# Edge tokens, mixer and sign-weight MLP in one kernel: row blocks for the first image, a new warm-up of TensorE, and a new order at four places

## The chip, the cores and the metric

The kernel runs on one core of a Trainium2 chip. The metric is the device time of one execution in microseconds (us). Before the change it is 346.78 us, the median of three runs (346.44 to 347.16).

## The reference, cut to what matters

Eight images (3 x 256 x 256) are turned to gray, two 3 x 3 convolutions with absolute values give 256 edge tokens of 256 features per image, and 77 text tokens are put behind them: S = 333 tokens. Then come a mixer with a scan, and an MLP whose weights are plus or minus one.

```python
gray  = einsum('bchw,c->bhw', x, GRAY)
edge  = abs(conv(gray, scharr)).sum(channels) / 2     # 256 tokens of 256 features
h     = concat([edge, txt])                           # 333 tokens
n     = layernorm(h)
# the mixer, on a second layernorm of n, its result added to n
mixed = conv1d(layernorm(n) * ln_g + ln_b, mix_w) + mix_b
u, x_state = tanh(mixed @ Wi + bi), tanh(mixed @ Wsin + bsin)
decay, select, g = (sigmoid(mixed @ W + b) for W, b in (Wd, bd), (Wsel, bsel), (Wg, bg))
state_t = decay_t * state_(t-1) + (1 - decay_t) * x_state_t          # over the 333 tokens
out   = (g * (select * states @ Wso + bso) + (1 - g) * u) @ Wout + bout
h     = h + n + out
# the MLP: 256 -> 1024 -> 1024 -> 256, each weight +1 or -1, relu between
h     = h + mlp(layernorm(h))
```

## The kernel before, in words

Five engines each run a program written by hand, and semaphores tie them. The order of the text is the order on the engine: nothing is scheduled anew. Image `b` passes the MLP in step `b`; in the same step image `b + 1` passes the mixer and image `b + 2` becomes tokens, so that steps 0 to 7 of the MLP follow a start in which image 0 goes through tokens and mixer alone.

**TensorE (PE).** A step holds `layer1` (quarters q = 0 to 3), `layer2` (q = 0 to 3) with the mixer's products between the quarters, and `layer3`. Every product of the MLP is made twice, with a high and a low half of the activations in 16 bits (L1169, L1170). At the end of a step stand `layer3(b, early)` (24 matmuls, L1222), `layer3_text` (16 matmuls for the text tile, L1233), the six transposes of `norm2` (L1057), `layer3(b, late)` (8 matmuls) and `text_to_tokens` (two transposes of `textT`, L1241); then the next step's `layer1` begins with 8 matmuls on `x2h` and `x2l` (L1178). Its second quarter writes the PSUM tile `psQ1`, in which layer 3's result stands, and so waits until `finish` on VectorE has read it (semaphore `fin`).

**ScalarE (ACT)** takes the high half of every result (`h0_high`, `h1_high`, L501; `x2_high`, L497), **VectorE (DVE)** the low half (`h0_low`, `h1_low`, L823; `x2_low`, L817). For the text tile ACT copies one half (`text_low_half`, L468, tile `textL`) and DVE adds the other (`sum_text`, L835, tile `textT`). DVE also makes gray images (`gray_green` L643, `gray_blue` L647), the 16 tap operations of an image's convolutions (`edges`, L663), and the mixer's convolution (`mix_taps`, two features of three operations, L741, L743, L746). Layer 2 may use its last two rows of weights only when `h0_low(b, 3)` is done (semaphore `r0l_ok`).

**The start.** Image 0 is loaded as three colours of 256 KB. ACT and DVE build six band matrices (L571, L671, L674), then gray; PE convolves the rows of a block of 128 with the band matrices (`conv_rows`, L1082), and the row at the seam of the two blocks comes by a small DMA and its own matmul (`conv_seam`, L1085). While image 0 is loaded PE multiplies the identity matrix by itself (`keep_busy`, L1079). ACT takes absolute values (L451), DVE adds them to tokens (`tokens_first`, L680), and a normalization follows, whose reciprocal root is on GpSimd (POOL). Step 0 has its own order on ACT and DVE (`first_step`), since the loop's steps do not fit it.

**SyncE (SP)** issues nearly all DMAs in order: per step six that shift gray rows, the next image, the text, and the stores.

## Time and profile before

| | us |
|---|---|
| median of three runs | 346.78 |
| lowest and highest | 346.44, 347.16 |
| the profiled execution, own time | 347.7 |
| its span, first to last instruction | 345.9 |

| engine | busy us | share |
|---|---|---|
| PE matmul | 337.2 | 97% |
| DVE | 269.6 | 78% |
| ACT | 153.4 | 44% |
| POOL | 27.4 | 8% |

1.8 us of the profiled execution's own time lie outside the span, and its time stands 0.9 us over the median. The granted clock is read as 1.00 over the span; at the start the durations of the matmuls tell more. All times below are counted from the span's start.

### The profile page before, as it was taken

Reading aid. Unit: us, or ns where it says so; the run is one execution under the profiler, and the core shown is the slowest. Engines: PE = TensorE matmul, PEld = TensorE weight load, DVE = VectorE, ACT = ScalarE, POOL = GpSimd, SP = SyncE. Lnnn points to the kernel's source line nnn. Section 1 sums busy time; section 2 is a strip of 40 time slices with the busy share of each in tenths; the row PEclk is TensorE's granted clock in tenths of the full one; section 3 lists DMA queues with packets and bytes.
Section 4 is the critical chain, followed back from the end, with each engine's and each line's share of the span. In section 5 each row is a group of like instructions: output and inputs, shape, how many; then the busy total and the mean of one; then the engine's idle time right before and its main releaser. Section 6 shows DMA issues by size and latency. Waiting matters only on the chain.

```text
span 345.9 us, 6006 instructions
## 1 busy us (share of the span) xinstructions
PE 337.2 (97%) x2232; PEld 238.7 (69%) x2232; DVE 269.6 (78%) x586; ACT 153.4 (44%) x269; POOL 27.4 (8%) x44
## 2 busy tenths in 40 slices
PE   7999999989999999999999999999999999999996
PEld 6866776667666765777666765777666866777665
DVE  5789799969998799978998799978998784625212
ACT  5378654338522564047622465046622455034110
POOL 5020200011001100001001100011001100000000
PEclk9999999999999999999999999999999999999999
DMA  6942200001400033001410033001200010001001
GB/s 193 319 114 65 92 11 0 2 0 42 146 17 0 1 102 100 2 0 40 122 39 0 0 97 104 0 0 42 70 2 0 2 39 2 0 1 41 2 0 39
DMA packets 15468, 16.00 MB, mean 46 GB/s; under 512 B 2310, under 2 KB 13667, under 8 KB 15447
## 3 DMA queue, kind: packets, MB, share of 16 engines
q1 hardware_dynamic: 14916, 15.37, 14.2%
q10 hardware_dynamic: 531, 0.35, 0.4%
q8 instruction: 13, 0.21, 0.2%
q14 instruction: 8, 0.07, 0.1%
HBM read 9.82 MB, written 2.73 MB: 36 GB/s over the span
## 4 chain that ended last, share of the span: by engine, by line
PE 78%; issue 11%; DVE 7%; ACT 2%; POOL 1%; DMA 0%; DVEq 0%; POOLq 0%
PE psQ L1169 22%; PE psQ L1170 21%; PE psA L1093 5%; PE psQ L1222 5%; PE psB L1162 4%; PE psB L1093 4%; PE psQ L1233 2%; PE psA L1057 2%; PE psB L1100 2%; PE psQ L1082 2%; DVE x2l L817 2%; PE psA L1152 2%; DVE outb L840 1%; PE psB L1104 1%; PE psB L1170 1%
## 5 line engine op out<-in xcount | busy, mean ns | idle before, releaser
L1169 PE MATMUL psQ<-r0h,w 128*128 128x333 f16 x512 | 145.9, 304 | 0.1
L1170 PE MATMUL psQ<-r0l,w 128*128 128x333 f16 x512 | 145.8, 304 | 0.0
L501 ACT ACTIVATE r<-psQ 128x666 f16<-128x666 f32 x32 | 23.2, 724 | 107.7 <-PE psQ L1170 107.7
L1169 PEld LDWEIGHTS psQ<-r0h,w 128*128 128x128 f16 x512 | 49.5, 97 | 27.3 <-issue 4.3
L663 DVE SCALAR_TENSOR_TENSOR edge<-gray,taps,edge 128x512 f32<-128x512 f32 x96 | 67.2, 746 | 0.2
L1170 PEld LDWEIGHTS psQ<-r0l,w 128*128 128x128 f16 x512 | 49.5, 97 | 23.0
L823 DVE SCALAR_TENSOR_TENSOR r<-psQ,r 128x666 f16<-128x666 f32 x32 | 27.3, 853 | 32.5 <-ACT r L501 32.5
L1222 PE MATMUL psQ<-w,r 128*128 128x256 f16 x224 | 26.7, 272 | 0.0
L414 POOL TENSOR_TENSOR rs<-var,neg_half 128x3 f32<-128x3 f32 x8 | 9.5, 1187 | 208.4 <-DVE var L799 208.4
L1222 PEld LDWEIGHTS psQ<-w,r 128*128 128x128 f16 x224 | 21.7, 98 | 2.9
L823 DVE SCALAR_TENSOR_TENSOR r0l<-psQ,r0h 128x666 f16<-128x666 f32 x24 | 19.8, 847 | 1.5 <-ACT r0h L501 1.5
L501 ACT ACTIVATE r0h<-psQ 128x666 f16<-128x666 f32 x24 | 16.9, 721 | 6.2 <-PE psQ L1170 4.8
L1169 PE MATMUL psQ<-x2h,w 128*128 128x333 f16 x64 | 18.8, 307 | 0.9
L1093 PE MATMUL psB<-mixT,w_in 128*128 128x333 f32 x64 | 19.5, 444 | 0.0
L1162 PE MATMUL psB<-w_out,zT 128*128 128x256 f32 (+1 forms) x84 | 19.3, 379 | 0.0
L1093 PE MATMUL psA<-mixT,w_in 128*128 128x333 f32 x60 | 18.9, 455 | 0.0
L410 POOL TENSOR_TENSOR rs<-var,neg_half 128x3 f32<-128x3 f32 x16 | 13.5, 862 | 66.2 <-DVE var L712 66.2
L1170 PE MATMUL psQ<-x2l,w 128*128 128x333 f16 x64 | 18.6, 304 | 0.0
L1162 PEld LDWEIGHTS psB<-w_out,zT 128*128 128x128 f32 (+1 forms) x84 | 14.7, 176 | 3.0
L1093 PEld LDWEIGHTS psB<-mixT,w_in 128*128 128x128 f32 x64 | 12.0, 189 | 6.1 <-issue 0.5
L1093 PEld LDWEIGHTS psA<-mixT,w_in 128*128 128x128 f32 x60 | 10.8, 190 | 5.8 <-issue 1.6
L462 ACT ACTIVATE norm<-h,nmr,rs 128x256 f32<-128x256 f32 x21 | 11.0, 588 | 6.0 <-DVE nmr L803 6.0
(144 smaller groups left out, 483.1 us busy)
## 6 DMA issues: line engine op xcount, KB each, us to landing
img<-in_x_dram SPq DMA_DIRECT2D x7, 768.0 KB, 5.0
gray<-gray SPq DMA_DIRECT2D x12, 225.8 KB
out_dram<-outb SPq DMA_DIRECT2D x7, 256.0 KB
k_raw<-in_L_ffn_k_dram SPq DMA_DIRECT2D x1, 1024.0 KB, 6.1
w_in<-in_w_pack_dram SPq DMA_DIRECT2D x1, 704.0 KB, 7.5
h<-in_txt_dram SPq DMA_DIRECT2D x8, 77.0 KB
out_dram<-outb SPq DMA_DIRECT2D x7, 77.0 KB
img<-in_x_dram SPq DMA_DIRECT2D x2, 256.0 KB, 3.6
```

The lines of the kernel that those rows point to most:

```text
L410: nc.gpsimd.tensor_tensor(rs1[:, form], var1[:, form], neg_half[:], ALU.pow).then_inc(pow1.sem, 1)
L414: nc.gpsimd.tensor_tensor(rs2[:], var2[:], neg_half[:], ALU.pow).then_inc(pow2.sem, 1)
L462: act_fn(norm2[:, t], h1[:, par, t], ACT.Identity, scale=rs2[:, t:t + 1], bias=nmr2[:, t:t + 1]).then_inc(norm2_ok.sem, 1)
L501: act_fn(dst[:, 2 * q:2 * q + 2, 0:S], src[:, :, 0:S], ACT.Relu).then_inc(done.sem, 1)
L663: V.scalar_tensor_tensor(edge[c][:], gray[:, par, dy, :, dx:dx + D], taps[:, tap:tap + 1], edge[c][:], ALU.mult, ALU.add).then_inc(edge_ac ...
L817: V.scalar_tensor_tensor(x2l[:, f, 0:S], A[:, f, 0:S], sgn[:, 0:1], x2h[:, f, 0:S], ALU.mult, ALU.subtract).then_inc(x2l_ok.sem, 1)
L823: V.scalar_tensor_tensor(dst[:, 2 * q:2 * q + 2, 0:S], src[:, :, 0:S], 0.0, high[:, 2 * q:2 * q + 2, 0:S], ALU.max, ALU.subtract).then_inc ...
L1093: last = mm(dst, w[:, k, f * P:(f + 1) * P], mixT[:, k], start=(k == 0), stop=(k == NF - 1))
L1162: last = mm(Bk[0:rows, t // 2, (t % 2) * D:(t % 2 + 1) * D], lhs, w_out[:, k], start=(k == 0 and t != 1), stop=(k == NF - 1), skip_group_c ...
L1169: mm(dst, lhs, high[:, k, 0:S], start=first, stop=False)
L1170: return mm(dst, lhs, low[:, k, 0:S], start=False, stop=last)
L1222: last = mm(dst, half[:, k, t * P:(t + 1) * P], w2[:, k], start=(k == 0 and part == 0 and t != 1), stop=(k == NH - 1 and part == 1), skip_ ...
```

## The change

It has seven parts; none adds or removes a computation of the result.

1. **Row blocks.** Image 0 is loaded as six DMAs of 128 KB (two blocks of 128 rows by three colours; ACT's queue issues the two green ones, SP's the other four). Gray is made block by block, and ACT's and DVE's work on it stands between the band matrices. PE starts to convolve block 0 while block 1 is still being made.
2. **Seams last.** The four `conv_seam` matmuls of image 0 stand behind all twelve `conv_rows`, by block; the absolute values and `tokens_first` follow by block.
3. **Warm-up.** A tile `calm` of zeros (128 x 128, set by POOL's first instruction) takes the identity's place in `keep_busy`. Two such matmuls run ahead of the two with one row (L1300, L1301), three behind them, where there were seven.
4. **VectorE at the start.** `w0_half(0)` and `w0_half(1)` each move back; the gray work for image 2 and ACT's two `edge_first` leave the start.
5. **Step 0** takes these up and has `edges`, `edge_fold`, `h1_high`/`h1_low` and `normalize2` in a new order.
6. **Second transposes ahead of the text tile**: PE transposes `norm2` before `layer3_text`; accordingly `x2_high` goes ahead of `text_low_half` on ACT and `x2_low` ahead of `sum_text` on DVE.
7. **Fourth low half ahead of the mixes**: `h0_low(b, 3)` goes ahead of `mix_taps(n, 0)` in every step.

```diff
@@ -350,8 +355,9 @@
             sp.dma_start(rows_one[:], row_pack.unsqueeze(0)).then_inc(ld_row, 16)
-            for c in (0, 2):
-                sp.dma_start(img[:, 0, c], x[0, c].rearrange("(j p) w -> p j w", p=P)).then_inc(ld_colour[c], 16)
+            for j in range(2):
+                for c in (0, 2):
+                    sp.dma_start(img[:, 0, c, j], x[0, c, j * P:(j + 1) * P]).then_inc(ld_block[c][j], 16)
             sp.sem_inc(st_out.sem, st_out.start)
@@ -428,19 +435,20 @@
             def gray_first(n, par):
-                if isinstance(n, int) and n == 0:
-                    act.wait_ge(ld_colour[0], 16)
-                else:
-                    wait(act, ld_img[par], n, 1)
+                wait(act, ld_img[par], n, 1)
                 act_fn(gray_a[:], img[:, par, 0], ACT.Copy, scale=GRAY[0]).then_inc(gray_red.sem, 1)
+
+            def gray_first_block(j):
+                act.wait_ge(ld_block[0][j], 16)
+                act_fn(gray_a[:, j], img[:, 0, 0, j], ACT.Copy, scale=GRAY[0]).then_inc(gray_red.sem if j else first_red, 1)
...
-            def edge_fold(n):
-                for c in range(2):
+            def edge_fold(n, channels=range(2)):
+                for c in channels:
                     wait(act, edge_acc, n, 15 + c)
@@ -449,6 +457,10 @@
                     act_fn(edge_abs[c][:, j], Q[j][:, c, 0:D], ACT.Abs).then_inc(first_abs, 1)
+
+            def edge_fold_block(j, c):
+                act.wait_ge(first_conv, 2 * j + c + 1)
+                act_fn(edge_abs[c][:, j], Q[j][:, c, 0:D], ACT.Abs).then_inc(first_abs, 1)
@@ -508,8 +520,11 @@
-                for q in range(NPAIR):
+                for q in range(NPAIR - 1):
                     h0_high(0, q)
+                for c in range(2):
+                    edge_first(2, 0, c, edge_init.sem, edge[c])
+                h0_high(0, NPAIR - 1)
                 normalize(1, 1)
@@ -522,11 +537,12 @@
                 h1_high(0, 2)
+                edge_fold(2, (0,))
+                h1_high(0, 3)
+                edge_fold(2, (1,))
                 normalize2(1, 1)
-                edge_fold(2)
-                h1_high(0, 3)
+                x2_high(1)
                 text_low_half(0)
-                x2_high(1)
                 normalize(2, 0)
@@ -557,8 +573,8 @@
                 if mixer:
+                    x2_high(n)
                     text_low_half(b)
-                    x2_high(n)
                 if tokens:
@@ -579,7 +595,8 @@
-            act.dma_start(img[:, 0, 1], x[0, 1].rearrange("(j p) w -> p j w", p=P)).then_inc(ld_colour[1], 16)
+            for j in range(2):
+                act.dma_start(img[:, 0, 1, j], x[0, 1, j * P:(j + 1) * P]).then_inc(ld_block[1][j], 16)
             act.wait_ge(table_set, 1)
@@ -587,9 +604,11 @@
             act.wait_ge(ident_set, 2)
-            for dx in range(3):
-                band_middle(0, dx)
-            gray_first(0, 0)
+            band_middle(0, 0)
+            gray_first_block(0)
+            band_middle(0, 1)
+            gray_first_block(1)
+            band_middle(0, 2)
             for dx in range(3):
@@ -598,8 +617,9 @@
             gray_first(1, 1)
-            edge_fold_first(0, 0)
-            edge_fold_first(0, 1)
+            for j in range(2):
+                for c in range(2):
+                    edge_fold_block(j, c)
             act.wait_ge(aff_set, 2)
@@ -613,10 +633,7 @@
             gate_u(0)
-            gate_g(0, (0,))
-            for c in range(2):
-                edge_first(2, 0, c, edge_init.sem, edge[c])
-            gate_g(0, (1,))
+            gate_g(0)
             w1_convert(3, NH - 1)
@@ -647,6 +664,23 @@
+            def gray_block(j):
+                if j:
+                    wait(dve, gray_red, 0, 1)
+                else:
+                    dve.wait_ge(first_red, 1)
+                dve.wait_ge(ld_block[1][j], 16)
+                V.scalar_tensor_tensor(gray_b[:, j], img[:, 0, 1, j], GRAY[1], gray_a[:, j],
+                                       ALU.mult, ALU.add).then_inc(gray_sum.sem if j else first_green, 1)
+                if j:
+                    wait(dve, gray_sum, 0, 1)
+                else:
+                    dve.wait_ge(first_green, 1)
+                dve.wait_ge(ld_block[2][j], 16)
+                dve.wait_ge(gray_clear, 2)
+                V.scalar_tensor_tensor(gray[:, 0, 1, j, 1:D + 1], img[:, 0, 2, j], GRAY[2], gray_b[:, j],
+                                       ALU.mult, ALU.add).then_inc(gray_sum.sem if j else first_gray, 1)
+
             order = [(1, 1), (1, 2), (0, 0), (0, 1), (0, 2), (2, 0), (2, 1), (2, 2)]
@@ -676,7 +710,7 @@
-                dve.wait_ge(first_abs, 4 * n + 3 + j)
+                dve.wait_ge(first_abs, 7 + j if n else 2 * j + 2)
                 V.tensor_tensor(h0[:, j], edge_abs[0][:, j], edge_abs[1][:, j], ALU.add).then_inc(first_tok, 1)
@@ -866,35 +900,36 @@
+                gray_green(2, 0)
                 h0_low(0, 0)
-                edges(2, 0, 0, 1)
+                gray_blue(2, 0)
                 h0_low(0, 1)
...
                 residual_bias(1, 1)
-                edges(2, 0, 1, 2)
                 h0_low(0, 3)
                 norm1_residual(1)
-                edges(2, 0, 2, 4)
+                edges(2, 0, 0, 3)
                 h1_low(0, 0)
...
                     mix_taps(1, f)
-                edges(2, 0, 4, 6)
+                edges(2, 0, 3, 5)
                 h1_low(0, 1)
-                edges(2, 0, 6, 7)
+                edges(2, 0, 5, 6)
                 scan_states(1)
-                edges(2, 0, 7, 11)
+                edges(2, 0, 6, 10)
                 blend(1)
-                edges(2, 0, 11, 14)
+                edges(2, 0, 10, 13)
                 h1_low(0, 2)
                 mixed_variance(1, 1)
-                edges(2, 0, 14, 16)
+                edges(2, 0, 13, 15)
                 norm2_bias(1)
+                edges(2, 0, 15, 16)
+                h1_low(0, 3)
                 tokens_done(2)
-                h1_low(0, 3)
                 tokens_variance(2)
+                x2_low(1)
                 sum_text(0)
-                x2_low(1)
                 norm1_bias(2, 0)
@@ -908,11 +943,10 @@
                     gray_blue(t, par)
-                if mixer:
-                    mix_taps(n, 0)
                 h0_low(b, 3)
                 if mixer:
-                    mix_taps(n, 1)
+                    for f in range(NF):
+                        mix_taps(n, f)
                 if tokens:
@@ -943,8 +977,8 @@
                 if mixer:
+                    x2_low(n)
                     sum_text(b)
-                    x2_low(n)
                 if tokens:
@@ -961,13 +995,11 @@
             dve.wait_ge(ident_set, 2)
-            for dx in range(3):
-                band_outer(0, dx)
-            dve.wait_ge(ld_colour[1], 16)
-            gray_green(0, 0)
-            dve.wait_ge(ld_colour[2], 16)
-            dve.wait_ge(gray_clear, 2)
-            gray_blue(0, 0)
+            band_outer(0, 0)
+            gray_block(0)
+            band_outer(0, 1)
+            gray_block(1)
+            band_outer(0, 2)
             for dx in range(3):
@@ -993,8 +1025,6 @@
             V.scalar_tensor_tensor(s_all[:, 0:1], s_mag[:, 0:1], 8.0 / H2_SCALE, s_mag[:, 1:2], ALU.mult, ALU.mult).then_inc(s_set, 1)
-            dve.wait_ge(ld_k[0], 16)
-            w0_half(0)
             dve.wait_ge(s_set, 1)
@@ -1013,14 +1043,15 @@
             residual_bias(0, 0)
-            w0_half(1)
+            dve.wait_ge(ld_k[0], 16)
+            w0_half(0)
             dve.wait_ge(mid_const, 7)
...
                 mix_taps(0, f)
-            norm1_residual(0)
-            gray_green(2, 0)
+            w0_half(1)
+            norm1_residual(0, (0, 1))
             scan_states(0)
-            gray_blue(2, 0)
+            norm1_residual(0, (2,))
             blend(0)
@@ -1076,7 +1107,7 @@
                 for _ in range(count):
-                    mm(Q[1][:, 0, 0:P], ident, ident, start=True, stop=True)
+                    mm(Q[1][:, 0, 0:P], calm[:], calm[:], start=True, stop=True)
@@ -1284,9 +1315,9 @@
                     layer3(b, early)
+                    transposes(norm2, norm2_ok, n, pe_t2)
                     wait(pe, r1l_ok, b, NPAIR)
                     layer3_text(b)
-                    transposes(norm2, norm2_ok, n, pe_t2)
                     layer3(b, late)
@@ -1295,30 +1326,36 @@
+            pe.wait_ge(calm_set, 1)
+            keep_busy(2)
             pe.wait_ge(ones_set, 1)
...
             mm(Bk[:, 1, 0:row_width], ones[:], rows_one[:], start=True, stop=True).then_inc(rows_psum, 1)
-            pe.wait_ge(ident_set, 2)
-            keep_busy(7)
+            keep_busy(3)
+            pe.wait_ge(first_gray, 1)
+            pe.wait_ge(band_set, 1)
+            conv_rows(0, 0, 0, 0)
+            pe.wait_ge(band_set, 2)
+            conv_rows(0, 0, 0, 1)
             wait(pe, gray_sum, 0, 2)
+            for dx in range(2):
+                conv_rows(0, 0, 1, dx)
             pe.wait_ge(band_set, 3)
+            for j in range(2):
+                conv_rows(0, 0, j, 2)
             for dx in range(3):
-                for j in range(2):
-                    conv_rows(0, 0, j, dx)
-            pe.wait_ge(band_set, 6)
+                pe.wait_ge(band_set, 4 + dx)
+                conv_rows(0, 1, 0, dx)
             for dx in range(3):
-                conv_rows(0, 1, 0, dx)
+                conv_rows(0, 1, 1, dx)
             pe.wait_ge(seam_w_set, 2)
...
             for j in range(2):
-                conv_seam(0, 0, j)
-            conv_seam(0, 1, 0)
-            for dx in range(3):
-                conv_rows(0, 1, 1, dx)
-            conv_seam(0, 1, 1)
+                for c in range(2):
+                    conv_seam(0, c, j)
             wait(pe, gray_sum, 1, 2)
-            pe.wait_ge(first_abs, 2)
+            pe.wait_ge(first_abs, 3)
             for dx in range(3):
```

TensorE at the start, before (`psQ` is the PSUM tile of the convolutions, `band` the band matrices):

```order
L1300 MATMUL psB<-rows_one,ones 128x18 [waits ld_row,ones_set]
L1301 MATMUL psB<-rows_one,ones 128x277
L1079 MATMUL psQ<-identw 128x128 [waits ident_set]
L1079 MATMUL psQ<-identw 128x128 x6
L1082 MATMUL psQ<-gray,band 128x256 [waits band_set,gray_sum]
```

and in the changed kernel:

```order
L1110 MATMUL psQ<-calm 128x128 [waits calm_set]
L1110 MATMUL psQ<-calm 128x128
L1333 MATMUL psB<-rows_one,ones 128x18 [waits ld_row,ones_set]
L1334 MATMUL psB<-rows_one,ones 128x277
L1110 MATMUL psQ<-calm 128x128 x3
L1113 MATMUL psQ<-gray,band 128x256 [waits band_set,first_gray]
L1113 MATMUL psQ<-gray,band 128x256 [waits band_set]
L1113 MATMUL psQ<-gray,band 128x256 [waits gray_sum]
```

The first convolution now waits for block 0 of gray alone, and only the third for the whole.

TensorE at the end of a step, before (L1233 is the text tile, L1057 the transposes of `norm2`):

```order
L1233 MATMUL psQ<-r,w 128x154 [waits r1l_ok]
L1233 MATMUL psQ<-r,w 128x154 x15
L1057 MATMUL psA<-identw,norm 128x128 [waits norm2_ok]
L1057 MATMUL psA<-identw,norm 128x78 [waits norm2_ok]
L1222 MATMUL psQ<-w,r 128x256 x8
L1241 MATMUL psQ<-identw,textT 77x128 [waits text_sum]
```

and in the changed kernel:

```order
L1088 MATMUL psA<-identw,norm 128x128 [waits norm2_ok]
L1088 MATMUL psA<-identw,norm 128x78 [waits norm2_ok]
L1264 MATMUL psQ<-r,w 128x154 [waits r1l_ok]
L1264 MATMUL psQ<-r,w 128x154 x15
L1253 MATMUL psQ<-w,r 128x256 x8
L1272 MATMUL psQ<-identw,textT 77x128 [waits text_sum]
```

The transposes and the text tile have changed places; `text_sum` is still waited for behind the same eight matmuls.

VectorE behind the third low half of a step, before:

```order
L647 SCALAR_TENSOR_TENSOR gray<-img,gray_b 128x2x256 [waits gray_sum]
L741 TENSOR_TENSOR mixT<-mixT,end_shift 128x2 [waits mid_ok]
L743 SCALAR_TENSOR_TENSOR mixT<-psA,mix_scale,mixT 128x332 [waits mix_a]
L746 SCALAR_TENSOR_TENSOR mixT<-psA,mix_scale,mixT 128x332 [waits mix_a]
L823 SCALAR_TENSOR_TENSOR r0l<-psQ,r0h 128x2x333 [waits r0h_ok]
```

and in the changed kernel:

```order
L664 SCALAR_TENSOR_TENSOR gray<-img,gray_b 128x2x256 [waits gray_sum]
L857 SCALAR_TENSOR_TENSOR r0l<-psQ,r0h 128x2x333 [waits r0h_ok]
L775 TENSOR_TENSOR mixT<-mixT,end_shift 128x2 [waits mid_ok]
L777 SCALAR_TENSOR_TENSOR mixT<-psA,mix_scale,mixT 128x332 [waits mix_a]
L780 SCALAR_TENSOR_TENSOR mixT<-psA,mix_scale,mixT 128x332 [waits mix_a]
```

The low half stands directly behind the gray image; the mixer's three operations follow it.

## Rows read from the trace of the kernel before

**Rows 1.** The page, busy time (us, share of the span) and instructions:

```profile
PE 337.2 (97%) x2232; PEld 238.7 (69%) x2232; DVE 269.6 (78%) x586; ACT 153.4 (44%) x269; POOL 27.4 (8%) x44
```

**Rows 2.** Waits of PE's weight loads: waiter, releaser, us in total, times, longest:

```profile
PEld psQ L1169 <- DVE outb L840: 3.3, 7, 0.5
...
PEld psQ L1169 <- DVE outb L844: 1.9, 7, 0.3
```

**Rows 3.** Timeline, TensorE, end of step 1: start, us, engine, line, operation, count:

```profile
115.94 1.25 PE L1233 MATMUL psQ<-r,w 128*128 128x154 f16 x16
117.03 0.73 PE L1057 MATMUL psA<-identw,norm 128*128 128x128 f32 x6
...
118.48 0.38 PE L1241 MATMUL psQ<-identw,textT 128*77 128x128 f32 x2
...
120.14 0.32 PE L1169 MATMUL psQ<-x2h,w 128*128 128x333 f16 x1
...
120.52 0.32 PE L1169 MATMUL psQ<-x2h,w 128*128 128x333 f16 x1
```

**Rows 4.** Timeline, ScalarE and VectorE, same stretch:

```profile
117.23 0.30 ACT L468 ACTIVATE textL<-psQ 128x154 f32<-128x154 f32 x1 [2.71 <-PE psQ L1233]
117.56 0.32 DVE L835 TENSOR_TENSOR textT<-psQ,textL 128x154 f32<-128x154 f32 x1 [0.42 <-ACT textL L468]
...
117.74 0.97 ACT L497 ACTIVATE x2h<-psA,sgn 128x333 f16<-128x333 f32 x2 [0.21 <-PE psA L1057]
...
118.31 1.04 DVE L817 SCALAR_TENSOR_TENSOR x2l<-psA,sgn,x2h 128x333 f16<-128x333 f32 x2 [0.43 <-ACT x2h L497]
...
119.34 0.74 DVE L840 SCALAR_TENSOR_TENSOR outb<-psQ,s_all,h 128x512 f32<-128x512 f32 x1
```

**Rows 5.** Timelines of ScalarE, VectorE and TensorE at the end of step 0:

```profile
72.60 1.58 ACT L462 ACTIVATE norm<-h,nmr,rs 128x256 f32<-128x256 f32 x3 [5.99 <-DVE nmr L803]
74.09 1.13 ACT L445 ACTIVATE edge_abs<-edge 128x512 f32<-128x512 f32 x2
75.13 0.70 ACT L501 ACTIVATE r<-psQ 128x666 f16<-128x666 f32 x1
...
75.25 0.69 DVE L691 TENSOR_TENSOR h<-edge_abs 128x512 f32<-128x512 f32 x1 [2.69 <-ACT edge_abs L445]
75.86 0.85 DVE L823 SCALAR_TENSOR_TENSOR r<-psQ,r 128x666 f16<-128x666 f32 x1
...
76.78 1.26 PE L1233 MATMUL psQ<-r,w 128*128 128x154 f16 x16 [1.19 <-DVE r L823]
```

**Rows 6.** Timelines of TensorE and VectorE, layer 2 of step 2:

```profile
127.50 0.30 PE L1170 MATMUL psQ<-r0l,w 128*128 128x333 f16 x1
127.83 0.30 PE L1169 MATMUL psQ<-r0h,w 128*128 128x333 f16 x1
...
126.84 0.84 DVE L823 SCALAR_TENSOR_TENSOR r0l<-psQ,r0h 128x666 f16<-128x666 f32 x1
```

**Rows 7.** Timelines of TensorE and VectorE at the start:

```profile
3.76 3.36 PE L1079 MATMUL psQ<-identw 128*128 128x128 f32 x14
7.04 5.40 PE L1082 MATMUL psQ<-gray,band 128*128 128x256 f32 x18
...
5.47 0.68 DVE L643 SCALAR_TENSOR_TENSOR gray_b<-img,gray_a 128x512 f32<-128x512 f32 x1
...
14.18 0.42 DVE L680 TENSOR_TENSOR h<-edge_abs 128x256 f32<-128x256 f32 x1 [1.08 <-ACT edge_abs L451]
...
15.91 0.43 DVE L680 TENSOR_TENSOR h<-edge_abs 128x256 f32<-128x256 f32 x1 [0.42 <-ACT edge_abs L451]
```

**Rows 8.** Groups of L1082 in 8 to 9 us, and in 10 to 11 us (busy us, mean ns):

```profile
L1082 PE MATMUL psQ<-gray,band 128*128 128x256 f32 x4 | 1.9, 634 | 0.0
...
L1082 PE MATMUL psQ<-gray,band 128*128 128x256 f32 x7 | 1.7, 379 | 0.0
```

**Rows 9.** The DMAs of the image tile, whole run:

```profile
DMA to landing us min/median/max: 2.8/4.1/6.3
```

8 lines of the change are left out of this document (7 added, 1 removed).

## The prediction

> **What bounds the kernel now.** I read the page's busy times first: TensorE works in 337.2 of 345.9 us, VectorE in 269.6 [rows 1]. Behind the start the kernel is as long as TensorE's queue, so a saving counts only where TensorE stands still or runs at half pace. The second view is the table of waits: in all seven changes of step TensorE waits for VectorE to read the old result out of `psQ1`, twice each time [rows 2]. The third is the timeline, where I compare the starts of neighbouring matmuls with their usual distance, 0.14 us for the MLP's. It shows three kinds of hole: at each change of step (0.31 and 0.09 us), in layer 2 before the last low half (0.1 to 0.2 us), and 1.35 us once, at the end of step 0 [rows 3, 5, 6]. The start is different: TensorE runs at half pace first, and then a chain from the absolute values over VectorE and GpSimd to the first transposes sets the time [rows 7, 8].
>
> **The fourth low half (part 7).** In step 2 a matmul starts at 127.83, 0.33 us behind the one before it, since `h0_low(b, 3)` runs from 126.84 to 127.69 behind the three operations of `mix_taps(n, 0)` [rows 6]. The hole is 0.33 - 0.14 = 0.19 us. Its like stands in five steps (88.3, 127.5, 166.7, 205.9, 245.1 us), 0.10 us in two and 0.2 us in three: 0.8 us. In front of the mixes the low half ends some 1.3 us earlier, which takes every one of them away. VectorE does the same work in the same stretch, so the second mix still ends at about 128.95; TensorE wants the first feature at about 128.8 and the second at 129.3, so both are in time, by 1.1 and by 0.3 us. **Sum: -0.8 us** (bounds 0, if another low half is late in its place, and -0.8).
>
> **The change of step (part 6).** Before: text tile 115.94, transposes 117.03, `textT`'s transposes 118.48, the second quarter's matmuls 120.14 and 120.52 [rows 3]. The text tile takes 117.03 - 115.94 = 1.09 us of the queue. Put behind the transposes, these start at 115.94 and all of `x2h` shifts 1.09 us: 116.65 to 117.62. `x2l` then starts at 117.22 and its second half at 117.71, to end at 118.27; the statistics for the next tokens are over by 117.14 and don't hold it. The text tile now ends 0.58 us later, and `textL` stands at 117.81 to 118.11. `sum_text` (0.32 us [rows 4]) must wait for `x2l`'s second half: 118.18 to 118.50. TensorE wants its result for a weight load at 118.37 and gets it at 118.55: **a new hole of about 0.19 us**. Then come the two transposes and the 8 matmuls on `x2` (1.36 us from the start of `textT`'s first transpose at 118.48 to the place of the next matmul at 119.84), all ready, and the second quarter starts at 118.67 + 1.36 = 120.03. Its releaser `outb` (0.74 us [rows 4]) can start at 118.68, when `layer3` late is done, and ends at 119.42, so both waits for it are gone. The second matmul of that pair then stands at 120.31 and not at 120.52: 0.2 us saved. Six changes of step behind step 0 give **-1.2 us**. The bounds are a gain of 0.39 each, if `sum_text` is not late (-2.3), and none, if it is 0.2 us later than I put it (0).
>
> **Step 0 (part 5).** Before, `normalize2` (72.60, 1.58 us) and two absolute values (74.09) stand ahead of `h1_high(0, 3)` at 75.13 on ScalarE, and `h1_low` follows at 75.86, so TensorE stands 1.35 us before the text tile at 76.78 [rows 5]. In the new order ScalarE takes the first absolute value at 72.36, `h1_high` when TensorE is done at 73.03, the second absolute value at 73.66 and `normalize2` from 74.18 to 75.76. `h1_low` runs 73.80 to 74.65. TensorE's transposes at 75.42 find the first two tiles ready and lose 0.05 us for the third. The text tile starts at 76.05, late layer 3 ends at 78.0, and `sum_text` ends at 78.19 behind `x2l`, a hole of 0.35 us; the second quarter's second matmul stands at 79.99 and not at 81.37. **Sum: -1.4 us.** For it step 0 takes in work of the start: on VectorE two gray operations of 0.68 us [rows 7], on ScalarE two copies of 0.7 us. VectorE's first low half goes from 42.52 to 42.80 at its end, TensorE's fourth quarter of layer 1 wants it at 42.83; the fourth low half goes from 46.35 to 46.68 and is wanted at 47.4; then VectorE had 0.75 and 0.4 us of idle time, and from 55 us on it stands one `edges` operation back, which it takes up at 72.5. Cover gone, each of these is worth its lateness; I take 0, with up to +0.5 for the range. The six DMAs that shift image 2's rows, and image 3 and text 2 queued behind them on SP, move from 28.8 us to 43.5 us; the shifted rows are first read at about 53.7, the image in step 1.
>
> **The start (parts 1 to 4).** Half pace first: 14 matmuls on the identity take 3.36 us [rows 7], and convolution matmuls stand 0.43 us apart up to 9.6 us and 0.215 after it (durations 634 and 379 ns [rows 8]). In the trace TensorE did two one-row products, 14 identity matmuls and the first five or six of the convolution before it rose. With blocks: ScalarE begins the first band matrix 0.2 us later (a second DMA issue stands ahead of its table load), VectorE makes it from 3.72, green of block 0 from 4.37, blue from 4.9 to 5.35, each 128 x 256 operation at 0.45 us, between the 0.35 of a band operation and the 0.68 of a whole gray. So the convolution starts at 5.45 and not at 7.04. Block 1 of gray ends at 6.9 as before, and the matmuls at half pace don't catch up with the band matrices. 32 matmul halves from 5.45, the first 10 at half pace if the pace rises at 9.6 again, end at 14.4 and not at 15.3. But `tokens_first` for block 0 needs the seam behind both channels: its matmuls end the 28th half, 13.56, and it starts at 14.19, where it now starts at 14.18 [rows 7]. The second `tokens_first` follows 1.26 us behind it on VectorE, at 15.45, not at 15.91 [rows 7]: **-0.45 us**, and VectorE is what is late next. Everything behind (statistics, GpSimd's root, transposes, mixes, scan) keeps its distances: `w0_half(0)` has the place of `w0_half(1)`, and `w0_half(1)` and two residuals (1.22 + 0.85 us) end at the instant at which the scan's inputs come from ScalarE. Bounds: 0, if loading by blocks gives back what the order saves, and -2.1, if the pace rises before the convolution (rival B).
>
> **The sum.** -0.8 - 1.2 - 1.4 - 0.45 = -3.85 us. The profiled execution of 347.7 us becomes 343.85 us (span 342.05). It stands 0.9 us over the median of 346.78; the median becomes **342.9 us**.
>
> **The rivals.**
> A, the forecast: 342.9 us, its own range 342.2 to 343.6.
> B, the pace rises earlier. The first matmuls start at about 1.05 us, the two blocks keep TensorE at work, and real data comes 1.6 us sooner. If it rises by 6.2 us in place of 9.6, 3.4 us at half pace become whole: up to 1.7 us, less the wait for the band matrices. The token chain then gains 1.6 us and not 0.45: 342.9 - 1.2 = 341.7. For it: the rise stood in mid-convolution in a stretch where nothing else changed. Against it: the two new matmuls fill 0.85 us only, and the wait for `rows_one` and for `first_gray` stand behind them. The Trainium skill (TensorE: Matmul & The Clock Gate, the part on the clock gate) says that half rate is the default and that activity releases it; by that rule earlier work can only help, and the result would be B's.
> C, the change doesn't do all it says: `sum_text` is so late that the change of step gains nothing, or low halves of step 0 are late. Without part 6's 1.2 us it is 344.1 us. For it: `sum_text` now stands behind two operations of 0.5 us, and the matmuls on `x2` queue behind its reader. Against it: the instants above.
> D, the DMAs. Six loads of 128 KB for three of 256: two more issues of 0.45 us push image 1 and the text back on SP. Loads of the image landed 2.8 to 6.3 us after their issue [rows 9]. If each small load costs as much as a large one, block 1's blue lands 0.9 us later, at 6.6, and image 1 at 9.2; VectorE gets to them at 6.4 and 9.9, so 0.2 us are lost: 343.3. If two loads more in SP's queue cost the start a fixed part of up to 2 us (under the least landing of 2.8 us [rows 9]), it is 344.9. The Trainium skill (DMA: Bandwidth & Descriptors, Bandwidth) advises to batch DMAs, small transfers being dominated by fixed cost; that rule speaks against part 1 and the result by it would be the second of these two; in the trace the three colours' loads overlap, which bears it out badly.
> E, slower than before: zeros don't hold the pace. From 35.2 to 37.8 TensorE does nothing but ten `keep_busy` matmuls, now on zeros. If it falls back to half pace before step 0 and needs as long to rise as at the start, from 3.76 to 9.6 us, step 0 loses half of 5.8 us = 2.9 us; counted from the one-row products (2.14 us) it is 3.7 us, and the start loses the 0.45 and up to 0.8 more, as zeros would not count there either. 342.9 + 3.7 + 1.25 = 347.9. It decides from 3.9 us lost on. Against it: the identity is nearly all zeros, and the pace held on it.
>
> **How the numbers follow.** A 0.5, B 0.17, C 0.17, D 0.11 (half at each price), E 0.05. The likeliest is A, 342.9. B lies at 341.7, C at 344.1, D at most at 344.9; a range from 341.3 to 344.6 takes in A, B and C and leaves out the far end of D, E, and step 0's +0.5 on top of C. A measurement of this kernel tells a difference of about 0.2%, 0.7 us. Faster by more than that is everything under 346.1: A to D, 0.94, less something for a sum of mishaps: 0.92. Within it 0.04, slower 0.04.
>
> **What would show it.** In the profile after: the wait of the weight loads of layer 1 for `outb` gone from all seven changes of step, and in its place a wait of `textT`'s transposes for `sum_text`, 0.2 us each; no hole in layer 2; 1.35 us gone at the end of step 0 and 0.35 in its place; first convolution at 5.45, second `tokens_first` at 15.45; pace rising at 9.6 (A) or by 6.2 (B). Wrong is the prediction if a step keeps its 39.2 us, if step 0 has holes before 55 us, or if matmuls at 39 to 45 us stand 0.28 us apart (E).

## The result and the profile after

The changed kernel took **343.26 us** (median of 4 executions, 343.0 to 343.55) beside 346.70 for the kernel before: ratio 0.9885, 95% interval 0.986 to 0.991. The forecast was 342.9 us. The profiled execution took 343.24 us of its own, with a span of 341.4; before it was 347.7 and 345.9. So the two traces differ by 4.5 us, the medians by 3.4: the profiled execution of before stood 0.9 us over its median, that of the changed kernel on it.

The page of the changed kernel, its span and busy times, which answer to [rows 1]:

```profile
span 341.4 us, 6007 instructions
...
PE 335.2 (98%) x2228; PEld 239.0 (70%) x2228; DVE 270.0 (79%) x588; ACT 154.5 (45%) x270; POOL 28.5 (8%) x45
```

TensorE is now busy for 98% of the span. Its weight loads' table of waits, the answer to [rows 2], has no line with `outb` in it any more; what releases them at the changes of step is now `textT`:

```profile
PEld psQ L1272 <- DVE textT L869: 1.7, 7, 0.6
```

TensorE's timeline at the end of step 0 and of step 1 (start, us, engine, line, operation, count, and in brackets idle time and what ended it), to be held against [rows 5] and [rows 3]:

```profile
75.00 1.25 PE L1264 MATMUL psQ<-r,w 128*128 128x154 f16 x16
76.09 1.04 PE L1253 MATMUL psQ<-w,r 128*128 128x256 f16 x8
77.45 0.45 PE L1272 MATMUL psQ<-identw,textT 128*77 128x128 f32 x2 [0.32 <-DVE textT L869]
...
79.16 0.30 PE L1200 MATMUL psQ<-x2h,w 128*128 128x333 f16 x1
...
114.18 1.25 PE L1264 MATMUL psQ<-r,w 128*128 128x154 f16 x16
115.26 1.03 PE L1253 MATMUL psQ<-w,r 128*128 128x256 f16 x8
116.20 0.44 PE L1272 MATMUL psQ<-identw,textT 128*77 128x128 f32 x2
116.48 0.73 PE L1209 MATMUL psQ<-x2h,w 128*128 128x333 f16 x4
117.05 0.73 PE L1209 MATMUL psQ<-x2l,w 128*128 128x333 f16 x4
117.62 0.30 PE L1200 MATMUL psQ<-x2h,w 128*128 128x333 f16 x1
...
117.90 0.31 PE L1200 MATMUL psQ<-x2h,w 128*128 128x333 f16 x1
```

The matmuls at 117.62 and 117.90 are the first and second pair of the second quarter, now 0.28 us apart; in [rows 3] they stood at 120.14 and 120.52. The hole at the end of step 0 has moved to 77.45 and shrunk: the first transpose of `textT` starts 0.60 us behind the matmul before it, where 0.11 is usual, so 0.49 us are lost. VectorE's timeline shows what it waits for:

```profile
75.36 0.25 DVE L732 BATCH_NORM_AGGREGATE mom<-st 128x2 f32<-128x6 f32 x2 [0.15 <-DVE st L740]
75.78 0.18 DVE L732 BATCH_NORM_AGGREGATE mom<-st 128x2 f32<-128x6 f32 x1 [0.17 <-issue]
...
76.14 1.03 DVE L851 SCALAR_TENSOR_TENSOR x2l<-psA,sgn,x2h 128x333 f16<-128x333 f32 x2
77.09 0.31 DVE L869 TENSOR_TENSOR textT<-psQ,textL 128x154 f32<-128x154 f32 x1
...
114.88 1.04 DVE L851 SCALAR_TENSOR_TENSOR x2l<-psA,sgn,x2h 128x333 f16<-128x333 f32 x2
115.84 0.31 DVE L869 TENSOR_TENSOR textT<-psQ,textL 128x154 f32<-128x154 f32 x1
...
116.34 0.75 DVE L874 SCALAR_TENSOR_TENSOR outb<-psQ,s_all,h 128x512 f32<-128x512 f32 x1
```

`sum_text` (L869) follows `x2l` in both places. In step 1 it ends at 116.15 and the transposes start at 116.20, with 0.06 us lost; in step 0 it ends at 77.40. As much again is lost between the two transposes: start to start they stand 0.17 us apart at every change of step, where the kernel before has 0.11 (the pair takes 0.44 to 0.45 us in place of the 0.38 of [rows 3]).

A mark that all kernels here have is the start of the second pair of matmuls in the second quarter of layer 1; the distance between two marks is called the step below. It stands at 40.99, 81.37, 120.52 ... 316.34 before and at 39.88, 79.16, 117.90 ... 311.86 after. So the traces differ by 1.11 us at the start, 1.10 in step 0 (40.38 against 39.28), and 2.27 in the six steps behind it.

The start, TensorE's timeline, then VectorE's, to [rows 7]:

```profile
1.00 1.22 PE L1110 MATMUL psQ<-calm 128*128 128x128 f32 x4 [1.00 <-POOL calm L391]
2.24 0.58 PE L1333 MATMUL psB<-rows_one,ones 1*128 1x18 f32 x2
2.65 1.27 PE L1334 MATMUL psB<-rows_one,ones 1*128 1x277 f32 x2
3.85 1.65 PE L1110 MATMUL psQ<-calm 128*128 128x128 f32 x6
5.30 6.72 PE L1113 MATMUL psQ<-gray,band 128*128 128x256 f32 x24
11.87 1.89 PE L1116 MATMUL psQ<-seam,seam_w 128*128 128x256 f32 x8
...
13.35 0.42 DVE L714 TENSOR_TENSOR h<-edge_abs 128x256 f32<-128x256 f32 x1 [1.44 <-ACT edge_abs L463]
...
14.57 0.39 DVE L714 TENSOR_TENSOR h<-edge_abs 128x256 f32<-128x256 f32 x1
```

The group of L1113 in 6 to 7.5 us and in 8.2 to 9.2 us (busy us, mean ns), the answer to [rows 8]:

```profile
L1113 PE MATMUL psQ<-gray,band 128*128 128x256 f32 x5 | 2.5, 666 | 0.0
...
L1113 PE MATMUL psQ<-gray,band 128*128 128x256 f32 x6 | 1.5, 379 | 0.0
```

The page rounds the granted clock to 1.00 over the whole span, but the trace's own clock record is at its high level (2.4 GHz) only from 7.92 us on; before it was from 9.59 us. The matmuls agree: at these instants the convolution's distance from start to start goes from 0.43 to 0.215 us, and it does so within one matmul of the record's instant in every trace below.

### The profile page after: what moved, and what is told of

Read it like the earlier page. It is cut to its first block, busy times and chain, and to the rows that moved or that the text cites. A ratio compares the mean times of both kernels' runs of the same rounds, so it can differ in the third digit from the quotient of the medians.

```text
span 341.4 us, 6007 instructions
## 1 busy us (share of the span) xinstructions
PE 335.2 (98%) x2228; PEld 239.0 (70%) x2228; DVE 270.0 (79%) x588; ACT 154.5 (45%) x270; POOL 28.5 (8%) x45
## 4 chain that ended last, share of the span: by engine, by line
PE 92%; DVE 5%; POOL 1%; issue 1%; ACT 0%; DVEq 0%; POOLq 0%
PE psQ L1200 24%; PE psQ L1201 24%; PE psQ L1253 6%; PE psA L1124 5%; PE psB L1193 5%; PE psB L1124 5%; PE psQ L1209 3%; PE psA L1088 2%; PE psB L1131 2%; PE psQ L1264 2%; PE psQ L1113 2%; PE psA L1183 2%; PE psB L1135 1%; PE psB L1200 1%; PE psB L1201 1%; PE psQ L1281 1%
## 5 line engine op out<-in xcount | busy, mean ns | idle before, releaser
L421 POOL TENSOR_TENSOR rs<-var,neg_half 128x3 f32<-128x3 f32 x8 | 9.5, 1187 | 205.8 <-DVE var L833 205.8
L417 POOL TENSOR_TENSOR rs<-var,neg_half 128x3 f32<-128x3 f32 x16 | 14.5, 919 | 63.4 <-DVE var L746 63.4
L509 ACT ACTIVATE x2h<-psA,sgn 128x333 f16<-128x333 f32 x16 | 7.8, 537 | 14.2 <-PE psA L1088 14.2
```

The costliest lines, as they stand in the source:

```text
L417: nc.gpsimd.tensor_tensor(rs1[:, form], var1[:, form], neg_half[:], ALU.pow).then_inc(pow1.sem, 1)
L421: nc.gpsimd.tensor_tensor(rs2[:], var2[:], neg_half[:], ALU.pow).then_inc(pow2.sem, 1)
L509: act_fn(x2h[:, f, 0:S], A[:, f, 0:S], ACT.Copy, scale=sgn[:, 0:1]).then_inc(x2h_ok.sem, 1)
```

## The experiments

Twelve kernels in three groups of four, each group on one chip with the kernel before beside it (11 runs a group, medians 347.80, 347.45 and 347.82 us). All diffs are against the changed kernel, all compute the whole result. The first group (the first four rows) has no changed kernel on its chip; its medians are held against those of the other two chips. "Rise" is the instant in the profiled execution from which the granted clock is at its high level; "tokens" is the start of the second `tokens_first`.

| kernel | median us (range) | ratio to before, 95% interval | rise | tokens |
|---|---|---|---|---|
| change_undone | 344.92 (344.18-345.50) | 0.9908, 0.9874-0.9943 | 8.32 | 14.87 |
| fourth_undone | 344.25 (343.67-344.43) | 0.9886, 0.9852-0.9919 | 7.64 | 14.42 |
| step0_end_undone | 344.97 (344.57-345.68) | 0.9911, 0.9877-0.9945 | 8.18 | 14.68 |
| warmup_undone | 344.24 (343.26-344.49) | 0.9881, 0.9847-0.9916 | 8.33 | 15.50 |
| after_again | 343.63 (342.88-344.26) | 0.9887, 0.9865-0.9909 | 7.12 | 14.29 |
| blocks_undone | 345.12 (344.21-345.78) | 0.9924, 0.9900-0.9947 | 12.64 | 17.43 |
| text_between | 343.11 (342.18-343.66) | 0.9868, 0.9846-0.9891 | 6.95 | 14.65 |
| seam_early | 343.05 (342.90-343.82) | 0.9873, 0.9852-0.9894 | 9.41 | 15.14 |
| after_third | 343.65 (342.68-344.35) | 0.9880, 0.9853-0.9907 | 7.31 | 14.22 |
| start_undone | 343.69 (342.76-343.91) | 0.9875, 0.9849-0.9901 | 9.16 | 15.70 |
| no_warmup | 344.67 (344.27-345.17) | 0.9910, 0.9885-0.9935 | 10.47 | 16.06 |
| both_moves | 342.55 (342.14-343.42) | 0.9857, 0.9829-0.9885 | 7.75 | 14.10 |

The changed kernel's own executions over all chips run from 342.68 to 344.35 (16, median 343.45). The intervals of the ratios are wide because the kernel before scatters from 346.4 to 349.9; for single parts the traces, step by step, are the finer measure.

**The changed kernel again** (no edit), as the measure of its two groups.

> The changed kernel itself, once more, so that the others of this group have it on the same chip: 343.3 us, and the granted clock at its high level from 7.9 us on, 8.4 at most, as in the five traces so far that have the three calm matmuls behind the one-row products.

> The changed kernel itself, as the measure of this group's chip: 343.3 to 343.7 us.

The time is as expected. The rise at 7.12 and 7.31 us lies below what was written down (7.64 to 8.32 us, from the four traces, not five, that had the calm matmuls by then): the same program has its rise at other instants in other executions. Its steps are equal to 0.01 us in all three traces; only the start moves, with the first mark at 39.88, 39.65 and 39.54 us.

**Part 6 undone.**

```diff
-                    transposes(norm2, norm2_ok, n, pe_t2)
                     wait(pe, r1l_ok, b, NPAIR)
                     layer3_text(b)
+                    transposes(norm2, norm2_ok, n, pe_t2)
...
-                    x2_high(n)
                     text_low_half(b)
+                    x2_high(n)
...
-                    x2_low(n)
                     sum_text(b)
+                    x2_low(n)
```

(on ScalarE and VectorE the same in step 0)

> The changed kernel with part 6 alone undone (text tile ahead of the second transposes, text_low_half ahead of x2_high, sum_text ahead of x2_low). By the holes read in the two traces: the wait for outb comes back at six changes of step, 0.39 us each, less the 0.06 us that textT's transposes now wait for sum_text, so 0.33 each, 2.0 us in all, and the median goes from 343.26 to 345.2. By the prediction's own term (0.2 each) it is 344.5. By the rival that the gain lies at the start and the change of step gives nothing, it stays at 343.3.

Median 344.92, 1.3 to 1.5 us over the changed kernel's medians (343.45 over all, 343.65 on another chip). The waits that [rows 2] showed are back in the table of waits of the weight loads, for all seven changes of step:

```profile
PEld psQ L1200 <- DVE outb L874: 3.3, 7, 0.5
...
PEld psQ L1200 <- DVE outb L878: 1.9, 7, 0.3
```

The distances between marks are 39.03 us in steps 1 to 5 and 38.96 in step 6, where the changed kernel has 38.98 in step 2 and 38.75 in the others: 1.42 us in all, not the 2.0 expected from the holes. Of the missing 0.6 us two pieces have a place. One is the second transpose of `textT`, which costs the changed kernel 0.06 us more at each change of step and was not counted. The other is step 2. There the changed kernel's matmuls on `x2h` start 0.33 us behind the second transpose, where 0.11 is usual, so 0.22 us are lost:

```profile
154.94 0.45 PE L1272 MATMUL psQ<-identw,textT 128*77 128x128 f32 x2
155.45 0.74 PE L1209 MATMUL psQ<-x2h,w 128*128 128x333 f16 x4
```

No releaser is shown for this wait. It stands in all twelve traces with part 6 and in neither of the two without it (before, change_undone). With both counted, a change of step comes out: 0.39 us of waits for `outb` go, the pairs behind them stand 0.02 us closer, and 0.06 twice is paid for `textT`, which leaves the 0.29 us that four of the six steps gained. In step 6 the waits that went were 0.07 us shorter. In step 0, however, the old order is the faster one, 39.13 against 39.27, since the hole in front of `textT`'s transposes isn't there. Part 6 is worth 1.42 - 0.15 = 1.27 us.

**Part 7 undone.**

```diff
-                h0_low(b, 3)
                 if mixer:
-                    for f in range(NF):
-                        mix_taps(n, f)
+                    mix_taps(n, 0)
+                h0_low(b, 3)
+                if mixer:
+                    mix_taps(n, 1)
```

> The changed kernel with part 7 alone undone (the first mix ahead of the fourth low half). If the holes of layer 2 return as they stood: 0.8 us, 344.1. If a later wait in the same step takes up what the hole loses (the steps would arrive at a change of step that waits anyway), nothing: 343.3. The trace should show the hole of 0.10 to 0.19 us behind the first six matmuls of layer 2 again in five steps.

Median 344.25, 0.6 to 0.8 us more. TensorE's timeline in layer 2 of step 2, then VectorE's, has the hole of [rows 6] again, 0.35 us from start to start where 0.14 is usual:

```profile
124.84 0.30 PE L1202 MATMUL psQ<-r0l,w 128*128 128x333 f16 x1
125.19 0.30 PE L1201 MATMUL psQ<-r0h,w 128*128 128x333 f16 x1
...
124.19 0.84 DVE L857 SCALAR_TENSOR_TENSOR r0l<-psQ,r0h 128x666 f16<-128x666 f32 x1
```

In the changed kernel the same low half starts at 122.94 and the same two matmuls stand 0.14 us apart:

```profile
124.86 0.30 PE L1201 MATMUL psQ<-r0l,w 128*128 128x333 f16 x1
125.00 0.30 PE L1200 MATMUL psQ<-r0h,w 128*128 128x333 f16 x1
```

The five steps are longer by 0.13, 0.20, 0.11, 0.19 and 0.20 us: 0.83 us.

**The end of step 0 undone.**

```diff
-                edge_fold(2, (0,))
-                h1_high(0, 3)
-                edge_fold(2, (1,))
                 normalize2(1, 1)
+                edge_fold(2)
+                h1_high(0, 3)
                 x2_high(1)
...
-                h1_low(0, 3)
                 tokens_done(2)
+                h1_low(0, 3)
```

> The changed kernel with the end of step 0 as before on ScalarE (normalize2 and both absolute values ahead of the fourth high half) and tokens_done ahead of the fourth low half on VectorE; the rest of step 0 as changed. If the 1.35 us stood there for this order: the hole returns, less the 0.49 us that are lost there now, so +0.9: 344.1. If the hole moves only (x2_high and sum_text as late as before): 0.3 or less.

Median 344.97, 1.3 to 1.5 us more, and step 0 takes 40.76 us against 39.27, 1.49 us more: more than either expectation. TensorE's timeline tells why. It now stands twice:

```profile
75.90 1.26 PE L1263 MATMUL psQ<-r,w 128*128 128x154 f16 x16 [0.62 <-DVE r L856]
77.00 1.04 PE L1252 MATMUL psQ<-w,r 128*128 128x256 f16 x8
79.06 0.44 PE L1271 MATMUL psQ<-identw,textT 128*77 128x128 f32 x2 [1.03 <-DVE textT L868]
```

The late low half costs 0.77 us ahead of the text tile and, by way of VectorE's queue, 1.19 ahead of `textT`'s transposes; less the 0.49 that the changed kernel has there, that is 1.47 of the 1.49 us. With part 6 in place the late low half is paid for twice. What the order is worth without part 6 was not run.

**`sum_text` between the halves of `x2_low`.**

```diff
-                    x2_low(n)
+                    x2_low(n, (0,))
                     sum_text(b)
+                    x2_low(n, (1,))
```

(the same in step 0; `x2_low` takes the features to do)

> The changed kernel with sum_text between the two halves of x2_low, in every step and in step 0. If the new holes in front of textT's transposes (0.49 us at step 0, 0.06 us at six changes) hang on VectorE's order alone: they go, and the second half of x2l is still in time for layer 1 (wanted some 0.9 us behind the transposes), so 0.87 us less: 342.4. If x2l's second half is late then: a hole of up to 0.3 us in layer 1's first quarter takes their place, and 342.8 to 343.3.

Median 343.11 against 343.63 on the same chip. Step 0 went from 39.27 to 38.82 us, each other step lost 0.03: 0.6 us by the trace, of the 0.87 expected. VectorE's timeline, then TensorE's:

```profile
76.64 0.56 DVE L851 SCALAR_TENSOR_TENSOR x2l<-psA,sgn,x2h 128x333 f16<-128x333 f32 x1
77.12 0.32 DVE L869 TENSOR_TENSOR textT<-psQ,textL 128x154 f32<-128x154 f32 x1
77.36 0.56 DVE L851 SCALAR_TENSOR_TENSOR x2l<-psA,sgn,x2h 128x333 f16<-128x333 f32 x1
...
77.50 0.44 PE L1274 MATMUL psQ<-identw,textT 128*77 128x128 f32 x2
77.78 0.73 PE L1211 MATMUL psQ<-x2h,w 128*128 128x333 f16 x4
78.35 0.73 PE L1211 MATMUL psQ<-x2l,w 128*128 128x333 f16 x4
```

The second half of `x2l` isn't late, since the four matmuls on `x2h` stand ahead of it. What is left in front of the transposes, 0.03 us a step, is the text tile's own chain: in step 1 VectorE is free early and `sum_text` waits for `textL` on ScalarE (0.35 us). The 0.06 us between the two transposes stay in every step.

**Part 3 undone; parts 1 and 2 undone; all three undone; no warm-up.** Four kernels on the start.

```diff
# warmup_undone
-            pe.wait_ge(calm_set, 1)
-            keep_busy(2)
...
-            keep_busy(3)
+            pe.wait_ge(ident_set, 2)
+            keep_busy(7)
```

> The changed kernel with part 3 alone undone: matmuls on the identity, none ahead of the two one-row products, 14 half matmuls of warm-up behind them. If the clock's rise doesn't hang on them: 343.3, and the granted clock rises at 7.9 us or at 9.6 us as in either trace. If they bring it forward: it rises at 9.6 us and the kernel takes up to 0.8 us more, 344.1. The 14 matmuls (3.36 us) could also end behind the first gray block, at 6.4 us, and the convolution would start 1 us later: then the second tokens_first stays within 0.2 us, since VectorE is late there.

```diff
# blocks_undone (the loads and the old order of the convolution; gray and absolute values likewise)
-            for j in range(2):
-                for c in (0, 2):
-                    sp.dma_start(img[:, 0, c, j], x[0, c, j * P:(j + 1) * P]).then_inc(ld_block[c][j], 16)
+            for c in (0, 2):
+                sp.dma_start(img[:, 0, c], x[0, c].rearrange("(j p) w -> p j w", p=P)).then_inc(ld_block[c][1], 16)
...
+            wait(pe, gray_sum, 0, 2)
+            pe.wait_ge(band_set, 3)
+            for dx in range(3):
+                for j in range(2):
+                    conv_rows(0, 0, j, dx)
```

> The changed kernel with parts 1 and 2 undone (three loads of 256 KB, whole gray operations, the convolution and its seams in the old order), with the calm warm-up kept. By the prediction's working, where blocks bring the convolution forward from 7.0 to 5.3 us and VectorE is late next, the start gives back what it gained: the second tokens_first goes from 14.57 to 15.4 or later, 0.8 to 1.3 us more, 344.1 to 344.6. If the saving of the start came from the clock alone (rise at 7.9 us, not 9.6, whatever TensorE does): nothing, 343.3. If idle time of TensorE from 5.5 to 6.9 us holds the clock's rise back beyond 9.6 us: 345 or more.

```diff
# no_warmup
             pe.wait_ge(calm_set, 1)
-            keep_busy(2)
...
-            keep_busy(3)
```

> The changed kernel without any of the five calm matmuls at the start; the two one-row products and the convolution stay where they are, and nothing else waits for the five. If idle time of TensorE (here before 2.2 us and from 3.9 to 5.3 us) puts the clock's rise off, as the 2 us of it in blocks_undone seem to have (rise at 12.64 us): rise at 10 us or later, half pace for over 2 us more, and 344.5 or more. If the rise follows something else: rise at 7 to 8.4 us as in the changed kernel, 343.5.

start_undone is blocks_undone with the edit of warmup_undone on top.

> The changed kernel with parts 1, 2 and 3 undone together: whole loads, the old order of the convolution and the 14 matmuls on the identity, so the start of the kernel before with the changed steps. If the start is worth what the prediction says: 0.45 us more than the changed kernel, 344.0. If it is worth what the two first traces differ by at the first quarter of layer 1: 1.1 us more, 344.7. With blocks_undone (1.5 us more) on record, this tells whether part 1 and part 3 need each other: 14 matmuls cover the wait for whole gray operations, five calm ones don't. The granted clock should rise between 8.3 and 9.6 us.

The kernels differ in how long TensorE stands before the convolution. Timeline of blocks_undone, and its group of L1113 in 10 to 12 us:

```profile
3.80 1.65 PE L1110 MATMUL psQ<-calm 128*128 128x128 f32 x6
7.08 6.88 PE L1113 MATMUL psQ<-gray,band 128*128 128x256 f32 x18 [1.63 <-DVE gray L662]
...
L1113 PE MATMUL psQ<-gray,band 128*128 128x256 f32 x7 | 3.2, 634 | 0.0
```

Timeline of no_warmup:

```profile
2.13 0.58 PE L1332 MATMUL psB<-rows_one,ones 1*128 1x18 f32 x2 [2.13 <-DMA rows_one<-in_row_pack_dram]
2.55 1.27 PE L1333 MATMUL psB<-rows_one,ones 1*128 1x277 f32 x2
5.17 2.08 PE L1113 MATMUL psQ<-gray,band 128*128 128x256 f32 x4 [1.36 <-DVE gray L681]
```

Where TensorE stood 1.63 and 1.36 us before the convolution, the rise came at 12.64 and 10.47 us and the kernels took 1.5 and 1.0 us more than the changed one on their chips. Where matmuls of no use filled the gap, with zeros or with the identity, it came between 6.95 and 9.59 us in twelve traces. no_warmup stood once more, 0.21 us ahead of 7.46, for the second block of gray, so its late rise need not be the work of the one gap alone. One profiled execution stands behind each of these two rises; the medians go the same way.

warmup_undone is the other half. Behind 14 matmuls on the identity (from 3.75 us on) its convolution starts at 6.90 us, although the first block of gray is ready at 5.60. The rise is no later than elsewhere (8.33), yet the second `tokens_first` comes at 15.50, not within the 0.2 us expected. Its median, 344.24, is 0.6 to 0.8 us over the changed kernel's, and its first mark at 40.83 us is no better than the old start's. So parts 1 and 3 need each other: blocks with the old warm-up have their first mark at 40.83 us, the calm warm-up without blocks at 42.51, neither of them at 40.76, both at 39.54 to 39.88. But the pair of them, against the old start, gained nothing that the times show: 343.69 and 343.65 us. In the traces the first mark is at 40.76 in start_undone and at 39.54 in after_third, 1.22 us; of this start_undone gets 0.29 back in step 0 (38.98 against 39.27). In the profiled executions that leaves 0.9 us (own times 343.78 and 342.84). The other five executions of each average 343.45 and 343.64, the other way round, and have no clock record of their start.

**Block 0's seams earlier, and both moves together.**

```diff
-            for dx in range(3):
+            for dx in range(2):
                 conv_rows(0, 1, 1, dx)
...
-            for j in range(2):
-                for c in range(2):
-                    conv_seam(0, c, j)
+            for c in range(2):
+                conv_seam(0, c, 0)
+            conv_rows(0, 1, 1, 2)
+            for c in range(2):
+                conv_seam(0, c, 1)
```

> The changed kernel with block 0's two seam matmuls ahead of the last convolution_rows of block 1 (part 2 relaxed by one step). If ScalarE's chain of four absolute values behind the last seam is what now sets the second tokens_first (12.50 to 14.18, then VectorE to 14.57): it comes at 13.9, 0.6 us less, 342.7. If GpSimd's root or the weights' DMA (k1 landed at 14.61) is late next: 343.3. If the seam rows themselves are late at 11 us: TensorE stands before them and nothing is gained, or up to 0.5 us lost.

> The changed kernel with sum_text between the halves of x2_low and block 0's seams ahead of the last conv_rows of block 1. The two act in different places (each change of step; the start), and each alone was 0.5 to 0.6 us under the changed kernel. If they add: 342.4 to 342.6. If the second is noise of the clock's rise (its profiled run had the rise at 9.4 us): 343.0.

seam_early's profiled execution had its rise at 9.41 us, so its start can't be held against traces with a rise at 7.1 or 7.9; its median was 0.6 us under the changed kernel's. In both_moves the rise was at 7.75 us, between those of fourth_undone and the first trace after (tokens at 14.42 and 14.57, so about 14.49 for the order of the changed kernel). VectorE's timeline of it, then TensorE's:

```profile
14.10 0.43 DVE L714 TENSOR_TENSOR h<-edge_abs 128x256 f32<-128x256 f32 x1
...
76.57 0.44 PE L1274 MATMUL psQ<-identw,textT 128*77 128x128 f32 x2
```

The second `tokens_first` at 14.10 is 0.39 us earlier, of 0.6 expected. With both, **342.55 us** against 343.65 on the same chip, its five executions 342.14 to 343.42, as expected for the case that the two add: 1.1 us, where the singles gave 0.5 and 0.6. By the traces it is 0.63 us for the first and about 0.4 for the second. This version is the fastest of all here. Why seam_early by itself had the lower median and the slower profiled execution (first mark 40.50 us against 39.65 in after_again) stays open.

**Not run alone** were part 4 and the half of part 5 that takes the gray work into step 0. start_undone has both, and with them the old start.

## Why the prediction was right, point by point

343.26 us lies in the range and 0.36 us over the forecast, in the likeliest case, A. Its steps did not all hold, and two misses of opposite sign met in the number.

- **Part 7, -0.8**: 0.83 us by the trace of fourth_undone, and the mixes came in time. Right in place and size.
- **Part 6, -1.2**: 1.42 us over the six changes of step. Both waits for `outb` went, as said. The new hole was put at 0.19 us each and measured 0.06. The step that failed: 0.17 us were taken from `sum_text`'s end to the transposes' start (118.50 to 118.67), where the trace has 0.05 (116.15 to 116.20). That would have made the gain 0.33 each. A term was missing the other way: the second transpose starts 0.06 us later behind the first than before. The gain was 0.29 in four steps, 0.06 in step 2 (the 0.22 us at 155.3 that no releaser explains) and 0.22 in the last.
- **Step 0, -1.4**: -1.10. Three terms were too small, by 0.29 us together. The hole in front of `textT`'s transposes was 0.49 and not 0.35, for VectorE started the third aggregation 0.25 us later than its distance, with nothing waited for (75.78 above); where it is not late, in start_undone, the hole is 0.20, so the chain itself was overrated here as in part 6. The second transpose took its 0.06. And a hole of 0.09 us at 43.10, at the head of layer 2, was taken at 0: the second low half, which now stands behind a gray operation of image 2, ends 0.21 us later behind the first mark than before. By the prediction's own list of signs, which has holes in step 0 before 55 us, this is one. No others stood there, and the range had up to 0.5 for them. The text tile's hole of 1.35 went entirely.
- **The start, -0.45**: here the numbers missed, and the reason given for them in part. The convolution started at 5.30 (forecast 5.45). The clock was forecast to rise at 9.6 us as before; in the three traces of the changed kernel it rose at 7.1 to 7.9, and the second `tokens_first` came at 14.2 to 14.6 and not at 15.45. That is rival B by half, and the traces differ by 1.1 us at the first mark. In the traces with the changed start the second `tokens_first` follows the rise with about half its lateness (7.12 and 14.29, 8.32 and 14.87, 10.47 and 16.06), so the pace has a part in it, and not VectorE alone. Two traces depart from this: warmup_undone, whose convolution starts late, and text_between, where with the earliest rise TensorE ran into gray data that wasn't there (0.35 us at 7.5). The times don't confirm a gain of 1.1 nor of 0.45: start_undone is as fast as the changed kernel. What the start is worth lies between nothing and 0.9 us and stays open; the answer would need clock records of executions that have none here.
- **The sum**: 3.37 us behind the first mark by the two traces, where 3.4 were forecast: step 0 was overrated by 0.3 and the steps underrated by as much, which is luck. This part is what the saving is made of. start_undone shows it with the old loads, convolution order and warm-up (part 4 stays changed): from the first mark to the last 271.70 us, against 275.35 before.
- **The median**: the profiled execution was forecast at 343.85 us and took 343.24, 0.6 less, the miss of the start. To come to a median, 0.9 us were then taken off, because the profiled execution of before stood that much over its median; that of the changed kernel stood on it. The first miss and the second, 0.9 the other way, leave the 0.36. That the median came so near is in part luck.
- **Rivals.** C is out: no wait of layer 1 for `outb` is left. D: the six loads of 128 KB landed between 2.85 and 6.02 us, the three of 256 KB before between 3.54 and 5.71, so block 1's blue came 0.3 us later than the whole blue before, not 0.9. Image 1 landed at 8.29 us in this trace (before 8.28) but at 9.38 and 9.64 in the other two of the changed kernel, which is D's 9.2. No cost of it is seen: these two traces have the earlier first marks. The Trainium skill's advice to batch (DMA: Bandwidth & Descriptors, Bandwidth) speaks for D; these traces show the late landing in two of three and no cost of it. E is out: behind the ten calm matmuls (34.1 to 36.5 us) the matmuls from 39.6 us on stood 0.14 us apart.
- **A slip in the chances**: A to D add up to 0.95, not 0.94; nothing hangs on it.

The hole of 0.09 us in step 0 (0.24 us from start to start where 0.14 to 0.15 is usual), with the low half ahead of it:

```profile
42.86 0.31 PE L1201 MATMUL psQ<-x2l,w 128*128 128x333 f16 x1
43.10 0.32 PE L1200 MATMUL psQ<-r0h,w 128*128 128x333 f16 x1
...
42.19 0.85 DVE L857 SCALAR_TENSOR_TENSOR r0l<-psQ,r0h 128x666 f16<-128x666 f32 x1
```

## What to carry to other kernels

A hole in the queue of the engine that bounds the kernel is worth about its own length, read as the distance from start to start less the usual one: part 7's edit gave back 0.83 us for holes read as 0.8, the end of step 0 1.49 for 1.47, and the change of step 0.29 each for 0.27. The last comes out only when the distances behind the hole are read too: the 0.06 us between two transposes shows in no wait and no idle time of the views. Before moving an operation forward on a helper engine, ask what it is moved past: `x2_low` ahead of `sum_text` freed one consumer and made the next one wait, and splitting it so that the wanted operation stands between its halves served both. At the start, where TensorE runs at half pace, earlier data was worth nothing here while the old warm-up stood in front of it, and a short warm-up without the earlier data cost 1.5 us. And a single trace tells a gain of a microsecond there no better than the spread of the rise allows.

## What the runs showed that was not expected

- The instant of the rise differs between executions of one program: 7.92, 7.31 and 7.12 us in the changed kernel. Nine of the traces are of kernels with the same instructions on TensorE up to 11 us, and their rises spread from 6.95 to 9.41 us. The Trainium skill (TensorE: Matmul & The Clock Gate, What's actually happening) says that the point of change varies from run to run. These traces agree, and the steps behind it repeat to 0.01 us.
- An instruction of VectorE can start late with no wait in the trace, and at the same place in the program each time: the third aggregation at the end of step 0 starts 0.32 us behind the second, where 0.07 is usual. It does so in all eleven traces with the changed start, but neither before nor in start_undone and blocks_undone, whose VectorE program has four instructions fewer ahead of it (187 against 191 in the traces). In these two the hole before `textT`'s transposes is 0.20 us and not 0.49. What causes it was not tried, nor what causes TensorE's 0.22 us in step 2.
- The kernel before has executions of 349.0 to 349.9 us in every group of 11 (9 of 33), and none between 348.1 and 348.9. Its one profiled execution isn't among them, so a late rise as their cause is only argued. No kernel with the changed steps had such a group.
